# A tile of x fetched by four transfers of 112, 7, 7 and 2 rows in place of one of 128

## The edit

The load of a tile of x is issued as four transfers of consecutive rows, each with its own count of 16 on the same semaphore; the waits go up from 16 to 64 a tile. The bytes are the same.

```diff
+X_BLOCKS = ((0, 112), (112, 7), (119, 7), (126, 2))
...
         def x_landings(t, buffer):
-            return (t - buffer) * 8 + 16
+            return (t - buffer) * 8 * len(X_BLOCKS) + 16 * len(X_BLOCKS)
...
-            sp.dma_start(x_rows[0][:, :], x[0:P, :]).then_inc(x_landed[0], 16)
+            for p, rows in X_BLOCKS:
+                sp.dma_start(x_rows[0][p:p + rows, :], x[p:p + rows, :]).then_inc(x_landed[0], 16)
...
-                    act.dma_start(x_rows[1 - buffer][:, :], x[bass.ds((t + 1) * P, P), :]) \
-                        .then_inc(x_landed[1 - buffer], 16)
+                    for p, rows in X_BLOCKS:
+                        act.dma_start(x_rows[1 - buffer][p:p + rows, :], x[bass.ds((t + 1) * P + p, rows), :]) \
+                            .then_inc(x_landed[1 - buffer], 16)
...
-            pe.wait_ge(x_landed[0], 16)
+            pe.wait_ge(x_landed[0], 16 * len(X_BLOCKS))
```

## What the kernel has to compute

```python
v_i = feature_emb[:, idx_i, :]
v_j = feature_emb[:, idx_j, :]
proj = jnp.einsum('bpe,pfe->bpf', v_i, W)
return proj * v_j          # (4096, 496, 64)
```

## The kernel as it stood

| what | value |
|---|---|
| time, median of 3 runs | 1345.23 us (1345.16 to 1345.39) |
| profiled execution, its time | 1345.19 us |
| profiled execution, its span | 1343.4 us |
| PE busy | 1084.8 us (81%) |
| VectorE busy | 876.8 us (65%) |
| GpSimd busy | 603.0 us (45%) |
| ScalarE busy | 328.7 us (24%) |
| moved by DMA | 562.17 MB, mean 418 GB/s |

### Its profile

How to read it: one execution, slowest core, us unless ns; L and a number is a source line. 1 busy time by engine, 2 the same in 40 slices (tenths; PEclk the granted TensorE clock), 3 DMA queues, 4 the chain that set the end, 5 groups by cost and what they waited for, 6 DMA issues and landing times.

```text
span 1343.4 us, 16668 instructions
## 1 busy us (share of the span) xinstructions
PE 1084.8 (81%) x5376; PEld 644.4 (48%) x5376; DVE 876.8 (65%) x1152; ACT 328.7 (24%) x321; POOL 603.0 (45%) x262
## 2 busy tenths in 40 slices
PE   8888878978779878788787797877988878878772
PEld 5544444544445444455444454544545444545451
DVE  6675656766667656667665676566675666766672
ACT  3222222322222222222222222222222222322220
POOL 3454344544445434445444454344444444544442
PEclk9998889989899888998888998889988889988896
DMA  9999999999999999999999999999999999999997
GB/s 387 429 428 429 432 430 431 426 421 429 423 407 418 418 419 436 420 415 418 419 433 415 427 418 418 404 421 427 418 416 417 427 421 425 415 414 427 421 427 316
DMA packets 34570, 562.17 MB, mean 418 GB/s; under 512 B 3840, under 2 KB 3840, under 8 KB 9984
## 3 DMA queue, kind: packets, MB, share of 16 engines
q1 hardware_dynamic: 30096, 529.54, 93.1%
q10 hardware_dynamic: 4464, 32.51, 5.8%
HBM read 41.94 MB, written 520.09 MB: 418 GB/s over the span
## 4 chain that ended last, share of the span: by engine, by line
DMA 54%; PE 31%; POOL 5%; issue 3%; ACT 2%; SPq 1%; DVE 1%; POOLq 0%; DVEq 0%
DMA out<-stage 54%; PE products L300 28%; POOL stage L244 5%; PE products L288 4%; ACT stage L275 2%; SPq L219 1%; DVE stage L362 1%; DMA x_rows<-x 0%; DVEq L360 0%; POOLq L139 0%; SPq L218 0%; POOLq L239 0%; POOLq L242 0%; POOLq L167 0%
## 5 line engine op out<-in xcount | busy, mean ns | idle before, releaser
L300 PE MATMUL products<-w,x_turned 64*128 64x512 f32 (+7 forms) x4864 | 1009.0, 550 | 205.3 <-DVE stage L362 199.5
L362 DVE TENSOR_TENSOR stage<-products,x_rows 128x1024 f32<-128x1024 f32 (+4 forms) x1152 | 876.8, 831 | 441.9 <-DMA out<-stage 276.9
L244 POOL TENSOR_TENSOR stage<-stage,x_rows 128x1024 f32<-128x1024 f32 x256 | 602.3, 2358 | 717.7 <-ACT stage L275 717.7
L300 PEld LDWEIGHTS products<-w,x_turned 64*128 64x128 f32 x4864 | 577.5, 198 | 578.8 <-DVE stage L362 301.5
L275 ACT ACTIVATE stage<-products 128x1024 f32<-128x1024 f32 x256 | 262.0, 1024 | 918.7 <-PE products L300 543.5
L288 PEld LDWEIGHTS products<-identity,x_rows 128*128 128x128 f32 x512 | 66.9, 163 | 94.0 <-DVE stage L362 63.8
L288 PE MATMUL products<-identity,x_rows 128*128 128x128 f32 x512 | 82.6, 314 | 27.8 <-DMA x_rows<-x 23.6
L253 ACT ACTIVATE x_turned<-products 128x1024 f32<-128x1024 f32 x64 | 65.6, 1024 | 70.9 <-PE products L288 70.7
L253 ACT ACT_TABLE_LOAD x1 | 1.3, 1283 | 0.7 <-PEq L385 0.7
L234 POOL TENSOR_SCALAR_AFFINE_SELECT identity<-identity 128x128 f32<-128x128 f32 x1 | 0.3, 292 | 0.2 <-POOL identity L232 0.2
L232 POOL MEMSET identity<- 128x128 f32 x1 | 0.2, 205 | 0.3 <-POOLq L385 0.3
## 6 DMA issues: line engine op xcount, KB each, us to landing
out<-stage SPq DMA_DIRECT2D x32, 3776.0 KB, 26.1
out<-stage SPq DMA_DIRECT2D x32, 3264.0 KB, 26.2
out<-stage SPq DMA_DIRECT2D x32, 2944.0 KB, 23.2
out<-stage SPq DMA_DIRECT2D x32, 2752.0 KB, 19.1
out<-stage SPq DMA_DIRECT2D x32, 2240.0 KB, 16.8
x_rows<-x ACTq DMA_DIRECT2D x31, 1024.0 KB, 12.6
out<-stage SPq DMA_DIRECT2D x32, 896.0 KB, 27.9
w<-wt SPq DMA_DIRECT2D x16, 512.0 KB, 14.3
```

The lines of the kernel that those rows point to most:

```text
L244: nc.gpsimd.tensor_tensor(here, here, x_of(h, buffer, "both", step * PLACES, PLACES), MULT) \
L300: done = nc.tensor.matmul(products[:, slot, half, place * EMBED:place * EMBED + n], x_turned[rows, buffer, TURNED_AT[i // 2], :], w[rows, ...
L362: done = nc.vector.tensor_tensor(stage_of(h, kind, step * PLACES + place, places), products_of(slot_of(buffer, n), kind, place, places), x ...
```

## Forecast, written ahead of the run

The prediction took the kernel as bound by DMA, at the slowest engine's pace. One row less there, 0.31 us a tile, saves 9.7 us over 31 tiles, with other costs inside slack: 1336 us, range 1330 to 1362.

## On the chip

The edit cost 1.4% of the run time.

The kernel became slower: 1364.17 us (1363.27 to 1364.31, four runs) against 1345.28 us (1345.16 to 1345.39, four runs beside them), a ratio of 1.0139 with a 95% interval of 1.0127 to 1.0152. That is 18.9 us more. The profiled execution took 1364.05 us, its span 1362.3 us.

A forecast was written before the change was run, and what follows sets the result against it.

The forecast's parts named there:

- Unequal engines, and the rest go at the pace of the slowest: Whole run: fast DMA engines run ahead, then wait for the single staging buffer; some 3% to spare (432 over 416 GB/s).
- If the slow engines are among 7 to 15, each tile gains one row: Loads of x: engines 7 to 15 carry seven rows for eight, gaining 0.31 us a tile, 9.7 us over 31 tiles.
- the third case: Loads of x: engines 2 to 6 carry nine rows for eight; no time or chance given for a slow one there.
- Engines 0 and 1 pay 0.63 us inside their slack: Loads of x: engines 0 and 1 carry ten rows for eight, 0.63 us or 1.5% of a tile, plus signals, within slack.
- That four transfers cost only their rows and signals: Loads of x: splitting priced only by extra rows, 314 ns each, and signals; about 0.7 us a tile on engines 0 and 1.
- Later landing of x stays off the path: Loads of x: landing, 12.6 us before the change and 0% of the last chain, may come later without costing time.
- The way to the other side: Engines equally fast, or slow one among 0 and 1: about 0.7 us a tile, 22 us, 1367 us; slower 0.28.

## Looking back

### Why the prediction was wrong

Forecast was 1336 us (1330 to 1362); 1364.2 us came. The main cause has two parts. 11.2 of the 18.9 us come with splitting the rows at all: with four even transfers of 32 rows, eight rows on every engine as before, the kernel took 1356.4 us, and with two of 64 it took 1355.8. The other 7.7 us come with the uneven rows, above all with the ninth row that the change put on the one slow DMA engine: its rows of x took 0.33 us a tile more than before, in a tile that grew by 0.44.

1. **"Unequal engines, and the rest go at the pace of the slowest": right.** In the store of 26,112 bytes a row, eight packets of 128 take 1011 ns and the others 968, and one of these eight ended that store last in 28 of 28 tiles (the fourth to the thirty-first). Between 50 and 250 us of the run before an engine is idle for under 0.1 us in 100; from 350 us on it is idle 0.7 to 2.3 us in 100 on average, as the prediction read the rate's fall from 432 to 416 GB/s.
2. **"If the slow engines are among 7 to 15, each tile gains one row": the step that failed.** The slow engine moved eight rows of x in a tile before the change and nine after it, so it is among the engines that were given more. In place of a gain of 0.31 us a tile came a loss: 0.235 us a tile against four even transfers, 6.1 us over 26 tiles, with 2.1 us more at the start. The rows of the profile didn't tell which engine is slow, and the forecast put its likeliest case on a number that nothing there supported. The prediction weighed a slow engine among 7 to 15 and one among 0 and 1; the third case, the five engines that it gave nine rows, had no price, and it is the one that came. The Trainium skill ("DMA: Bandwidth & Descriptors", Latency and other measured facts) calls engines 7 and 15 usually slower. This trace disagrees, if the short transfers run on the lowest-numbered engines, as the same page has it: then 7 and 15 carried seven rows, and the slow engine carried nine.
3. **"Engines 0 and 1 pay 0.63 us inside their slack": mis-sized.** The slack was read as 3% of a tile from two rates; by the durations of the packets, an ordinary engine was idle for about 0.55 of the 41.24 us of a tile, 1.3%, and two rows with their signals are 0.65. The rest of the rate's fall is packets that took longer. With ten rows on two engines and eight on the slow one, the kernel took 1358.9 us, 0.20 us a tile more than with even rows, and the slow engine ended the store of 26,112 bytes last in only 9 of 28 tiles.
4. **That four transfers cost only their rows and signals: the term that was missing, and the larger one.** A signal takes 9 ns, as small as thought. But rows split over transfers land more slowly. The first load of x began alone on the engines and took 3.6 us as one transfer and 5.2 us as two of 64 rows, with 616 ns a row for 309 at the median; as two halves of the columns, all 128 rows in each, it took 3.8 us. From 12 to 52 us, where the second tile's x lands beside the weights and the first stores follow, the rate was 424 GB/s with one transfer, 387 with the change, 395 and 392 with four and two even ones, and 426 with two column halves. With this goes the start's loss of the even splits, 5.3 to 5.6 us. What fits all of these is that fewer rows in a transfer change which engine writes which partitions, so that engines share a way into SBUF. The Trainium skill ("SBUF — State Buffer", Door 1: The DMA port swizzle) says that the first 64 partitions reach only half of the 16 ports, and that a transfer's bandwidth goes by the ports that it reaches; the doubled 616 ns for 309 agree with it. The trace doesn't show a packet's partitions, so this last step is argued, and that it depends on rows against columns is shown. Halves of the columns also leave each engine the rows of x in HBM that it reads, so no run here rules out the reading side.
5. **"Later landing of x stays off the path": right.** It isn't in the chain of waits after the change either, and TensorE's waits for x in the transposes went from 44.6 to 48.6 us in all.
6. **The way to the other side** (two extra rows on the first two engines, 22 us, 1367 us) came close in time, but by luck: the larger part of the loss was not in it, and the slow engine was neither of the two. The range ended at 1362, below this rival's own price.

Open is the rest of the steady loss of a split. Even transfers lengthen a tile by 0.166 us (two) and 0.205 (four), where one and three signals on each engine explain 0.009 and 0.027. Two column halves leave about 0.05 us a tile unexplained, and a whole load with three small transfers beside it 0.09. The slow engine has no slack for any of it. Followed packet by packet, its rows of x took as long with even transfers as before, and its store packets about 0.15 us a tile longer with two and 0.20 with four: nearly all of the loss sits in its stores. Why they take longer isn't shown, nor why that engine is slow.

### What to carry to other kernels

Where the DMA sets the pace, ask which engine ends last and what it carries: 0.3 us more on the slowest of 16 is 0.3 us a tile, while what is taken off the others comes back as idle time. Before moving rows between engines, find out from the packets which one is slow, and measure an even split with as many transfers beside the uneven one. A load that reaches all 128 partitions in one transfer is not to be cut by rows without need; if it must be cut, cutting the columns cost 4.3 us here and cutting the rows 10.5.

### What was not expected of the hardware

- One of 16 DMA engines moved its packets some 4% more slowly (1011 ns for 968 at 26,112 bytes) through the whole run, and one did in the trace of every kernel here; with equal work on all engines it ended that store 6.9 us behind the other fifteen.
- One transfer of 128 rows and two of 64 are not the same load: 3.6 and 5.2 us for the same megabyte, begun with nothing else in flight.
- Store packets of 17,920 bytes took 667 ns at the median but 723 on average: from the ninth tile to the thirtieth some 29 of the 128, those around the start of a load of x, took 0.8 to 1.1 us, and in the last two tiles, beside which no load starts, none did.
